# Graph network on one core: push messages merged over pairs of columns, and layernorm steps in two instructions

### Which function is being tuned?

```python
h = relu(layernorm(x));  X = h
for _ in range(3):                           # layer 1: three pushes along the edges
    X = segment_sum(w[:, None] * X[src_of_layer], dst_of_layer, N)
x = x + X
x = x + sage_conv2(relu(layernorm(x)), ...)  # layer 2: two mean aggregations, W1, W2
h = relu(layernorm(x))                       # layer 3
x = x + (1 + eps) * h + segment_sum(relu(h[src] + edge_attr), dst, N)
h = relu(layernorm(x))                       # layer 4
x = x + segment_sum(h[src] * w[:, None], dst, N)
```

### What does the change do?

In the pushes, messages of equal source are merged over a pair of columns instead of one: a second selection matrix `selx` compares a column with its mate, and a second matmul adds the mate's messages into the same output. In the first push a row repeated in the pair's other column is found by one more reduction and one addition for each batch of four columns. The blocks alternate by pair, so the wait for landed adds comes once in two columns and is for the pair two pairs ago. There are 128 more rows for repeated messages, and the clearing of the tables is in 16 parts, not 12. Outside the pushes, the elementwise steps of two operands (layernorm's subtraction, square and product, and the additions) and a few others are issued as two instructions of 14 columns in place of one of 28.

```diff
+        selx = xs[:, CC * P:2 * CC * P]
...
             def add_column(r, i, c, k):
-                n, s, b = NCH * r + c, c % 2, k % BLK
-                if n or k >= BLK:
-                    pool.wait_ge(adds_done[b], i * (32 * PER_ROW) + 16 * (PER_ROW * n + k // BLK))
+                n, s, b = NCH * r + c, c % 2, k // GROUP % BLK
+                if k % GROUP == 0 and (n or k >= GROUP * BLK):
+                    pool.wait_ge(adds_done[b], i * (32 * PER_ROW) + 16 * (PER_ROW * n + k // (GROUP * BLK) * GROUP))
                     pool.nop(nofuse=True)
-                if c and k == BLK - 1:
+                if c and k == GROUP:
                     pool.sem_inc(arow_free, 1)
...
                         for k in range(CC):
-                            ins = nc.tensor.matmul(m2[:, k * F:(k + 1) * F], sel[:, k * P:(k + 1) * P], amsg[:, k * F:(k + 1) * F],
-                                                   start=True, stop=True)
+                            nc.tensor.matmul(m2[:, k * F:(k + 1) * F], sel[:, k * P:(k + 1) * P], amsg[:, k * F:(k + 1) * F],
+                                             start=True, stop=False)
+                            j = k ^ 1
+                            ins = nc.tensor.matmul(m2[:, k * F:(k + 1) * F], selx[:, k * P:(k + 1) * P], amsg[:, j * F:(j + 1) * F],
+                                                   start=False, stop=True)
...
-            def by_columns(step):
+            def by_columns(step, parts=4):
-                n = CC // 4
-                for q in range(4):
+                n = CC // parts
+                for q in range(parts):
                     ins = step(slice(q * n, (q + 1) * n))
-                done(ins)
+                return done(ins)
+
+            def halves(out_, a_, b_, op):
+                by_columns(lambda t: V.tensor_tensor(out_[:, t, :], a_[:, t, :], b_[:, t, :], op), 2)
...
-                done(V.tensor_tensor(xc3, xv, bc(mean[:, :], F), ALU.subtract))
-                done(V.tensor_tensor(sq3, xc3, xc3, ALU.mult))
+                halves(xc3, xv, bc(mean[:, :], F), ALU.subtract)
+                halves(sq3, xc3, xc3, ALU.mult)
...
-                done(V.tensor_tensor(sq3, xc3, bc(rs[:, :], F), ALU.mult))
+                halves(sq3, xc3, bc(rs[:, :], F), ALU.mult)
...
                 copy(srcst[:, :], src_i[:, of(i, c)]).then_inc(srcst_ready, 1)
+                dve.wait_ge(srcst_ready, i * 2 + (n + 1))
+                for k in range(GROUP):
+                    done(copy(v3(mate[:, :], GROUP)[:, :, k], v3(srcst[:, :], GROUP)[:, :, 1 - k]))
                 for q in range(TILES4):
...
                     V.tensor_tensor(v3(sel[:, 4 * q * P:4 * (q + 1) * P], P), v3(dup[(s + q) % 2][:, :], P),
-                                    bc(srcst[:, 4 * q:4 * q + 4], P), ALU.is_equal).then_inc(sel_ready, 1)
+                                    bc(srcst[:, 4 * q:4 * q + 4], P), ALU.is_equal)
+                    V.tensor_tensor(v3(selx[:, 4 * q * P:4 * (q + 1) * P], P), v3(dup[(s + q) % 2][:, :], P),
+                                    bc(mate[:, 4 * q:4 * q + 4], P), ALU.is_equal).then_inc(sel_ready, 1)
                     dve.wait_ge(sel_ready, i * (2 * TILES4) + (batch + 3))
                     if r == 0:
                         done(V.tensor_tensor(lowsel, sel[:, 4 * q * P:4 * (q + 1) * P], low, ALU.mult))
                         done(V.tensor_reduce(rep[:, 4 * q:4 * q + 4], v3(lowsel, P), axis=AX.X, op=ALU.add))
+                        both = selx[:, 4 * q * P:4 * (q + 1) * P].rearrange("p (a b j) -> p a b j", a=2, b=GROUP)[:, :, 0, :]
+                        done(V.tensor_reduce(s1[:, 0:2], both, axis=AX.X, op=ALU.add))
+                        second = v3(rep[:, 4 * q:4 * q + 4], GROUP)[:, :, 1]
+                        done(V.tensor_tensor(second, second, s1[:, 0:2], ALU.add))
```

More of the change, by code:

```diff
@@ L36 @@
 DUMP = EP
-NODE_ROWS = EP + P
-AROWS = [EP + P, EP + P, EP + P + NN]
+NODE_ROWS = EP + 2 * P
+AROWS = [EP + 2 * P, EP + 2 * P, EP + 2 * P + NN]
 PUSHES = 3
@@ L41 @@
 ROUNDS = R0 + 4
-CLEARS = 12
-ZW = (EP + P) * AROW // P // CLEARS
+CLEARS = 16
+GROUP = 2
+ZW = (EP + 2 * P) * AROW // P // CLEARS
 PER_ROW = CC // BLK
@@ L102, in gnn_kernel @@
         sel = xs[:, 0:CC * P]
[L103 to L107, removed]
+        selx = xs[:, CC * P:2 * CC * P]
+        o = 2 * CC * P
+        arow = [xs[:, o + k * W:o + (k + 1) * W] for k in range(2)]
+        low = xs[:, o + 2 * W:o + 2 * W + 4 * P]
+        lowsel = xs[:, o + 2 * W + 4 * P:o + 2 * W + 8 * P]
+        amsg = xs[:, o + 2 * W + 8 * P:o + 3 * W + 8 * P]
+        o = 0
         def part(n):
@@ L134, in gnn_kernel @@
         aidxst = [sb(f"aidxst{s}", [P, CC], I32) for s in range(2)]
-        srcst = sb("srcst", [P, CC])
+        srcst, mate = sb("srcst", [P, CC]), sb("mate", [P, CC])
         b4, rep = sb("b4", [P, CC]), sb("rep", [P, CC])
@@ L173, in gnn_kernel @@
         neg = sb("neg", [1, 2], I32)
-        ocol, dcol, zcol, floor = (sb(n, [P, 1]) for n in ("ocol", "dcol", "zcol", "floor"))
+        ocol, zcol, floor = (sb(n, [P, 1]) for n in ("ocol", "zcol", "floor"))
+        dcol = sb("dcol", [P, CC])
         tp, m1 = [ps(f"tp{k}", [P, 512]) for k in range(2)], [ps(f"m1{k}", [P, 512]) for k in range(2)]
@@ L254, in _ @@
                 sp.dma_start(t[CARRY_ROWS:CARRY_ROWS + P, :], zrow).then_inc(zero_rows, 16)
-            sp.dma_start(by_row[2][DUMP:DUMP + P, :], zeros[:, 0:AROW]).then_inc(dump_clear, 16)
+            sp.dma_start(by_row[2][DUMP:DUMP + 2 * P, :].rearrange("(p n) f -> p (n f)", p=P), zeros[:, 0:2 * AROW]).then_inc(dump_clear, 16)
             av = by_row[0].rearrange("(p n) f -> p (n f)", p=P)
@@ L269, in _ @@
             for k in range(CLEARS):
-                sp.wait_ge(amsg_ready, k + 1)
+                sp.wait_ge(amsg_ready, min(k + 1, NCH - 2))
                 sp.dma_start(av[:, k * ZW:(k + 1) * ZW], zeros).then_inc(adds_clear[1], 16)
@@ L378, in _ @@
             pool.iota(ocol[:, :], [[0, 1]], base=CARRY_ROWS, channel_multiplier=1, allow_small_or_imprecise_dtypes=True).then_inc(iotas, 1)
-            pool.iota(b4[:, :], [[0, PER_ROW], [1, BLK]], base=0, channel_multiplier=0, allow_small_or_imprecise_dtypes=True).then_inc(iotas, 1)
-            pool.iota(dcol[:, :], [[0, 1]], base=DUMP, channel_multiplier=1, allow_small_or_imprecise_dtypes=True).then_inc(iotas, 1)
+            pool.iota(b4[:, :], [[0, CC // (GROUP * BLK)], [1, BLK], [0, GROUP]], base=0, channel_multiplier=0, allow_small_or_imprecise_dtypes=True).then_inc(iotas, 1)
+            pool.iota(dcol[:, :], [[0, PER_ROW], [P, GROUP]], base=DUMP, channel_multiplier=1, allow_small_or_imprecise_dtypes=True).then_inc(iotas, 1)
             pool.iota(zcol[:, :], [[0, 1]], base=ZERO_ROW, channel_multiplier=1, allow_small_or_imprecise_dtypes=True).then_inc(iotas, 1)
@@ L1053, in sage_in @@
                 if agg is not None:
-                    V.tensor_tensor(ahv[:, :, 0:F], *agg, ALU.mult)
+                    for t in (slice(0, CC // 2), slice(CC // 2, CC)):
+                        V.tensor_tensor(ahv[:, t, 0:F], agg[0][:, t, :], agg[1][:, t, :], ALU.mult)
                 V.tensor_scalar(ahv[:, :, F:2 * F], xn, 0.0, None, ALU.max).then_inc(ah_ready, 1)
@@ L1061, in sage_root @@
                     done(copy(msg_to, m2_out(0)))
-                done(V.tensor_tensor(t3, m2_out(out_half), b2b.unsqueeze(1).to_broadcast([P, CC, F]), ALU.add))
+                halves(t3, m2_out(out_half), b2b.unsqueeze(1).to_broadcast([P, CC, F]), ALU.add)
                 dve.sem_inc(m2_free, 1)
-                done(V.tensor_tensor(xv, xv, t3, ALU.add))
+                halves(xv, xv, t3, ALU.add)
             def nodes_1(s, i, k, ln_at, mm_at):
@@ L1068, in nodes_1 @@
                 dve.wait_ge(dn_in, i * 2 + (k + 1))
-                done(V.tensor_tensor(v3(xc[:, :], F), d2[:, :, 0:F], d2[:, :, F:AROW], ALU.add))
+                halves(v3(xc[:, :], F), d2[:, :, 0:F], d2[:, :, F:AROW], ALU.add)
                 done(copy(dn3, v3(xc[:, :], F)))
@@ L1078, in nodes_2 @@
                 done(V.tensor_scalar(xn, xn, 0.0, eps1, ALU.max, ALU.mult))
-                done(V.tensor_tensor(dn3, dn3, xn, ALU.add))
+                halves(dn3, dn3, xn, ALU.add)
                 dve.sem_inc(dn_done, 1)
@@ L1099, in rows_of @@
                 cols = of(i, c)
-                done(V.tensor_scalar(s1[:, :], fidx[:, cols], dcol[:, :], None, ALU.subtract))
+                done(V.tensor_tensor(s1[:, :], fidx[:, cols], dcol[:, :], ALU.subtract))
                 done(V.scalar_tensor_tensor(s1[:, :], rep[:, :], 0.0, s1[:, :], ALU.is_equal, ALU.mult))
@@ L1103, in rows_of @@
                 for rows, to in ((s1, aidx[2]), (s2, push_idx)):
-                    done(V.tensor_scalar(rows[:, :], rows[:, :], dcol[:, :], float(BLK), ALU.add, ALU.mult))
-                    done(V.tensor_tensor(to[:, cols], rows[:, :], b4[:, :], ALU.add))
+                    done(V.tensor_tensor(rows[:, :], rows[:, :], dcol[:, :], ALU.add))
```

(19 more changed lines are left out.)

### Where does the old version spend its time?

How to read it: one execution, slowest core, us unless ns; L and a number is a source line. 1 busy time by engine, 2 the same in 40 slices (tenths; PEclk the granted TensorE clock), 3 DMA queues, 4 the chain that set the end, 5 groups by cost and what they waited for, 6 DMA issues and landing times.

```text
span 5918.2 us, 39057 instructions
## 1 busy us (share of the span) xinstructions
PE 1733.2 (29%) x8303; PEld 1375.0 (23%) x8303; DVE 2673.2 (45%) x4574; ACT 782.7 (13%) x1610; POOL 4267.3 (72%) x3563
## 2 busy tenths in 40 slices
PE   5553423322432314332302332233233322230000
PEld 3332422221332313232301222222122212220000
DVE  8776434331221203121206776555466657775331
ACT  4452000000000000000001221111122212120000
POOL 6774677775777775777777776777577767764777
PEclk9776555555555555555555555666555555555555
DMA  5112434332222222222222222111111112212110
GB/s 170 38 38 60 91 62 82 59 57 31 27 27 21 21 8 44 21 27 21 14 18 62 73 70 63 41 49 50 40 50 49 49 42 61 61 50 68 47 42 14
DMA packets 293433, 283.74 MB, mean 48 GB/s; under 512 B 214186, under 2 KB 246224, under 8 KB 290176
## 3 DMA queue, kind: packets, MB, share of 16 engines
q0 software_dynamic: 245280, 63.27, 13.6%
q1 hardware_dynamic: 39888, 174.81, 8.3%
q10 hardware_dynamic: 8192, 44.96, 2.1%
HBM read 155.39 MB, written 135.17 MB: 49 GB/s over the span
## 4 chain that ended last, share of the span: by engine, by line
POOL 58%; issue 30%; DMA 6%; DVE 3%; PE 1%; POOLq 1%; ACT 0%; DVEq 0%; SPq 0%; ACTq 0%
POOL g L446 33%; POOL adds L473 20%; DMA adds<-xs,aidxst 5%; POOL out_dram L535 5%; PE m L777 1%; POOLq L473 1%; POOLq L469 0%; DMA st<-adds,idx 0%; PE tp L771 0%; DVE late L873 0%; DMA sums<-carry,cidx 0%; PE m L696 0%; DVE xc L1037 0%; DVE sq L1038 0%; DVE var L1039 0%
## 5 line engine op out<-in xcount | busy, mean ns | idle before, releaser
L473 POOL DMA_INDIRECT adds<-xs,aidxst x1176 | 1847.8, 1571 | 703.8 <-issue 557.9
L446 POOL DMA_INDIRECT g<-sums,idxst x1176 | 1216.4, 1034 | 381.6 <-issue 372.6
L771 PE MATMUL tp<-identx,srcst 128*128 128x128 f32 x1176 | 271.0, 395 | 1263.1 <-DVE srcst L867 1194.0
L777 PE MATMUL m<-xs 128*128 128x32 f32 x2352 | 510.5, 401 | 400.9 <-DVEq L1135 223.8
L777 PEld LDWEIGHTS m<-xs 128*128 128x128 f32 x2352 | 504.9, 332 | 413.3 <-DVEq L1135 230.6
L690 PE MATMUL tp<-identx,ah 128*128 128x128 f32 x784 | 180.7, 386 | 1119.2 <-DVE ah L1055 1119.2
L535 POOL DMA_INDIRECT out_dram<-g,idxst x392 | 398.0, 1015 | 150.2 <-issue 127.6
L771 PEld LDWEIGHTS tp<-identx,srcst 128*128 128x128 f32 x1176 | 195.6, 201 | 1331.9 <-issue 1199.6
L446 POOL DMA_INDIRECT g<-adds,idxst x392 | 409.7, 1045 | 124.8 <-issue 124.8
L696 PE MATMUL m<-hid,wts 128*128 128x512 f32 x448 | 314.5, 796 | 585.5 <-ACT hid L559 585.5
L446 POOL DMA_INDIRECT g<-in_x_dram,idxst x392 | 379.9, 969 | 128.7 <-issue 128.4
(11 more groups left out here) (195 smaller groups left out, 3778.5 us busy)
## 6 DMA issues: line engine op xcount, KB each, us to landing
adds<-late SPq DMA_DIRECT2D x24, 1048.0 KB, 4.0
adds<-dl ACTq DMA_DIRECT2D x28, 896.0 KB, 4.5
g<-adds SPq DMA_DIRECT2D x28, 896.0 KB, 4.6
dl<-adds SPq DMA_DIRECT2D x28, 896.0 KB, 4.6
sums<-late SPq DMA_DIRECT2D x56, 448.0 KB, 2.5
adds<-xs,aidxst POOLq DMA_INDIRECT x1176, 3.1
g<-sums,idxst POOLq DMA_INDIRECT x1176
e<-sums SPq DMA_DIRECT2D x42, 448.0 KB, 3.6
```

The lines of the kernel that those rows point to most:

```text
L446: pool.indirect_dma_start(g[s][:, k * width:(k + 1) * width], None, tab, bass.IndirectOffsetOnAxis(idxst[s][:, k:k + 1], 0)).then_inc(g_fu ...
L473: pool.indirect_dma_start(adds[r][:, :], bass.IndirectOffsetOnAxis(aidxst[s][:, k:k + 1], 0), arow[s][:, k * F:(k + 1) * F], None, bounds_ ...
L771: ins = nc.tensor.transpose(dup[(s + q) % 2][:, u * P:(u + 1) * P], srcst[:, 4 * q + u:4 * q + u + 1].to_broadcast([P, P]), ident[:, :])
L777: ins = nc.tensor.matmul(m2[:, k * F:(k + 1) * F], sel[:, k * P:(k + 1) * P], amsg[:, k * F:(k + 1) * F], start=True, stop=True)
```

### How long did it take before?

| what | value |
|---|---|
| time, median of 3 (lowest to highest) | 5930.76 us (5925.61 to 5933.65) |
| the profiled execution: own time, span | 5919.94 us, 5918.2 us |
| busy share of the span: POOL, DVE, PE, ACT | 72%, 45%, 29%, 13% |
| chain that ended last, by engine | POOL 58%, issue 30%, DMA 6%, DVE 3%, PE 1% |
| first and last adding DMA start | 566.8 us, 3077.1 us |
| adding DMA (L473), all 1176: shortest, median, longest | 1541, 1541, 2452 ns |
| idle before them, ended by: issue, an earlier add's landing | 557.9 us, 145.9 us |
| adding DMA from 600 to 1350 us (first push): count, busy, idle | 343, 550.7 us, 200.6 us |
| gathers from the sums (L446), 1176: shortest, median, longest | 940, 944, 1854 ns |
| longest idle of POOL before an add, ended by issue | 46.7 us |

### What was predicted before the run?

The prediction took GpSimd's indirect DMAs to bound the kernel: adds in the pushes, gathers in the rounds. Savings of 43 (pushes 2 and 3), 0 (push 1) and 85 (rounds with final rows) made about 128 us: 5803 us, from 5720 to 5885.

### Did it help?

Change in run time: -3.0%.

| | before | changed |
|---|---|---|
| time, median (lowest to highest) | 5930.68 us (5925.61 to 5933.65) | 5750.91 us (5750.49 to 5753.97) |
| ratio, with its 95% interval | | 0.9699 (0.9682 to 0.9716) |
| the profiled execution: own time, span | 5919.94 us, 5918.2 us | 5753.97 us, 5752.3 us |

The kernel is 180 us faster.

The account below looks back on a forecast made before the run.

Parts of the forecast that it names:

- Pushes 2 and 3: Adds there: 0.10 us saved on each of 784, 75 us, less 32 for longer starts, leaving 43 saved.
- the longer starts: Selection and merge before the adds of pushes 2 and 3: about 16 us more at each, 32 in all.
- the one gap of 46.7 us between pushes: Idle time in pushes 2 and 3, left out to get 0.42 us from an add to the next.
- Push 1: Selection and merge become the limit, about 60 us a chunk against 61; longer start and shorter last chunk about cancel: 0.
- Rounds: Gathers there, averaging 1034 ns: 45 ns saved on each of 1,568 by halved two-operand steps of VectorE, 70 us.
- final rows: Final rows, counted with the rounds: some 15 us saved.
- half of the gathers' excess: Gathers in the rounds: about half of the 90 ns between mean 1034 and median 944 comes back, 45 ns each.
- The way to slower: Push 1 takes 68 us a chunk, halves free nothing: 98 us more against 43 saved, 5986 us; slower given 0.10.

### Why was the prediction right, and where its terms were off?

The main cause of the 180 us: about 112 come from the pushes, where an adding DMA now waits for a landing three or more columns back and not two, and about 65 from the rounds, where GpSimd's gathers are held less by VectorE's two-operand instructions. With the two-instruction steps alone the kernel took 5863.1 us, with the pairs alone 5815.8, against 5928.1 before. The forecast was 5803 us with 128 saved, and the large terms had the right sign; the point lies 52 us above the measured time.

**Pushes 2 and 3, forecast 43 us saved, measured 87.5.** The forecast took 0.10 us off each add and gave 32 us back for the longer starts. The starts came out as forecast: 35.0 us became 49.6 and 33.5 became 49.8, 31 us in all (by its own terms the forecast would have been 34, since seven compares of 0.69 us are 4.8 us and not 4). The saving for each add was put too small, in part by a misread row: from the idle time of the stretch from 1900 to 2700 us the forecast took off "the one gap of 46.7 us between pushes". That gap stands ahead of the first push (46.75 us before the add at 566.79); the one in the stretch read is 33.5. So the idle time before an add was 0.453 us and not 0.42, and it became 0.304, where 0.32 was expected. Over both pushes, without the starts, 1586 us became 1468, 0.151 us for each of 784 adds.

That the distance does it, and not the smaller number of waits, is shown by two runs: with a wait before each add for the same far landing the time was 5748.7 us, unchanged; with half the waits but for the add two columns back it was 5863.6, the 5863.1 of the two-instruction steps alone: the push part's net gain was gone. In the trace of the kernel before an add of pushes 2 and 3 lands 3.05 us after its start (median; the slowest of all three pushes 7.8), and none of 781 starts sooner than 0.82 us after the landing two columns back; 527 start just then. 3.05 and 0.82 make 3.87 us for two adds, and two adds without a wait follow in 3.72 (1.86 each in the changed kernel): a landing of usual length holds the next add already, and a slow one for longer. With the far wait 780 of 781 adds followed after the shortest gap, 0.31 us at most. Much of the idle time that the near wait cost was listed as "issue" and not as a wait for a DMA: from before to after, the idle time ended by landings fell by 106 us and that listed as issue by another 83.

**Push 1, forecast even, measured 13 us saved with its start.** That selection and merge would become the limit was right: GpSimd now waits for the eviction in 12 of its 14 chunks, 3.4 us each (41 us), and a chunk took 59.0 us from eviction to eviction where 60 was forecast. The first add starts 24.3 us later. What was mis-sized is the rest: from its first add on, push 1 took 857.4 us before, 61.2 for each of 14 chunks, and 819.7 after, 13 chunks at 59.0 and a last one at the adds' own faster pace. That is 37.7 us less (13 times 2.2 and some 9), not the 24 that would have cancelled the start.

**Rounds, forecast 70 us saved, measured 67; final rows, forecast 15, measured none.** The mean gather from the sums went from 1034 to 996 ns and that from the adds from 1045 to 983, 1568 gathers in all. Of the steps that run beside the final rows only layernorm's were split, and their indirect DMAs went from 1015 to 1011 ns; the misses of the two smaller terms, push 1 and the final rows, nearly cancel. That half of the gathers' excess came back, as forecast, is in part luck. Of the 146 us that all 1568 gathers lost before over the 944 ns of an undisturbed one, 115 were lost under two-operand instructions of 28 columns; that part fell by 81, to well under half, while the rest rose from 31 to 43 us.

**Why halves help.** The rows show a hold that ends with the instruction that was met. Of the 390 gathers that met a two-operand instruction of 28 columns, 307 lost over 0.025 us, and 294 of these lost, to within 0.03 us, what was left of the instruction 0.12 us into the gather; with halves it was 173 of 193, with quarters 255 of 387, and most of the others lost less. Two-operand instructions of 28 columns cost 390 gathers 115 us, two halves cost 464 gathers 34 us, and 180 gathers that met a reduction of the same 1.09 us lost nothing. The Trainium skill, page "SBUF — State Buffer", section "SBUF: two separate sides", says that a VectorE instruction with two inputs in SBUF and a GpSimd operation that reads SBUF exclude each other, and that the one that comes second waits for the whole instruction of the other. The trace agrees: a gather that met a 1.09 us product 0.67 us after that one's start took 0.30 us more than the shortest, and one that met the first of two halves was let in between them; and 50 gathers that met an addition of the same length with one of its two inputs in PSUM, where the matmuls put their results (`xc<-m,wts`), 0.4 us before its end on average, lost nothing. By that rule alone quarters should have helped again; they didn't: with four instructions of 7 columns the kernel took 5764.1 us, 13 more than with two, and each gather that met one still lost 0.08 us. The trace tells where: layernorm's square and product cost their gathers 44 us whole, 3 us in halves and 20 us in quarters, all other two-operand steps 71, 31 and 26. In halves nearly all gathers that met these two steps (165 of 172) had started within 0.09 us of the start of a half and lost nothing. So the halves' gain is in part a timing that the quarters lost; no run varied that timing alone.

**The way to slower** that the forecast named asked for 68 us a chunk in push 1 and for halves that free nothing. Neither came: 59.0 us, and 65 us from the halves.

### What carries over to other kernels?

When a chain of DMAs waits for its own landings, ask how many issues back the landing lies: here moving it from two columns back to a pair two pairs back was worth 112 us, even at twice the matmuls and a longer start for each push, while the number of waits was worth nothing. Add to the landing what passes from it to the next start (0.82 us here). Idle time that the profile calls issue can hold such waits; a quiet stretch of the same engine (0.30 us here) tells what the floor is. Where GpSimd issues indirect DMAs back to back, cut VectorE's long two-operand instructions in two and measure before you cut again: here a second cut gave nothing (13 us, or 0.2%, slower).

### What did the runs show of the hardware that was not expected?

- A wait on a semaphore that is already met, with its no-operation, cost GpSimd nothing between indirect DMAs: 586 more of them left the issue time at 474.9 us against 474.5. A wait that does hold costs more than the landing: an add started no sooner than 0.82 us after the landing that it waited for (527 of 781 in pushes 2 and 3 of the kernel before within 0.01 us of that).
- A gather under a two-operand instruction loses what is left of it 0.12 us into the gather (294 of 307 held gathers at 28 columns, to within 0.03 us). The mean for a meeting need not follow the length: 0.29 us at 28 columns (1.09 us), 0.07 at 14 (0.62 us), 0.08 at 7 (0.39 us).
- Reductions of 1.09 us on the same data held no gather (180 meetings in the kernel before, no loss), while scans of 0.6 us did (103 meetings, 16 us in the changed kernel).
- A second matmul added into the same output costs what the first does: 28 matmuls took 12.2 us, and with 56 the merge took 24.1 up to the eviction.
